# Filter stage: down rows and columns in float32 on four 64x64 tiles, with two banks in turn for the up rows

### What is the reference?

```python
def _upfirdn2d_sep(x, f, up, down, pad, gain):
    fr = f[::-1]                       # 12 taps
    xr = conv(x,  fr down the rows,    stride down, lhs_dilation up)
    xr = conv(xr, fr along the columns, stride down, lhs_dilation up)
    return xr * gain

y = _upfirdn2d_sep(x, up_filter, 2, 1, (11, 10, 11, 10), 4.0)   # 128x128 -> 266x266
y = y + bias[None, :, None, None]
y = where(y >= 0, y, y * 0.2) * sqrt(2)
y = clip(y, -256, 256)
y = _upfirdn2d_sep(y, down_filter, 1, 2, (0, 0, 0, 0), 1.0)      # 266x266 -> 128x128
x = x + conv0(gn(x));  x = x + y(gn(x))     # x: (8, 512, 128, 128) float32
```

### What was edited?

The down rows and the down columns become float32 matmuls on four tiles of 64x64 of the array: a chunk of 128 input rows is cut into two row tiles, each with only the 37 (or 32) output columns that its part of the band reaches, and the lower row tile writes one PSUM bank, the upper another. ScalarE and VectorE copy one half each, and VectorE adds the five columns in which the two overlap. The columns of the up pass are put in another order for this (up_p). The remainders take 128 partitions, two halves of 64. The output of each pair, not of each four images, is added to xh, in two parts and a remainder. The up rows of successive images go to banks 6 and 7 in turn. GpSimd no longer splits the remainder columns and rows into two parts. Several copies of the attention stage walk the same data with the pixel column innermost.

```diff
-        dz_ps = [ps[:, i, :] for i in (4, 5)]
+        dz_a = ps[:, 4, 0:4 * DA].rearrange("p (k h) -> p k h", h=DA)
+        dz_b = ps[:, 5, 0:4 * DB].rearrange("p (k h) -> p k h", h=DB)
+        o_a = ps[:, 4, OUT0:OUT0 + 2 * DA].rearrange("p (r w) -> p r w", w=DA)
+        o_b = ps[:, 5, OUT0:OUT0 + 2 * DB].rearrange("p (r w) -> p r w", w=DB)
...
-        s1_ps = ps[:, 6, :]
+        s1_ps = [ps[:, i, 0:UP] for i in (6, 7)]
...
# GpSimd
-                    nc.gpsimd.tensor_copy(high, whole).then_inc(s_ych, 1)
-                    nc.gpsimd.tensor_tensor(low, whole, high, ALU.subtract).then_inc(s_yq, 1)
+                    nc.gpsimd.tensor_copy(kept[:, i % HALF - 1:i % HALF + 1, :, :],
+                                          yb[:, (i - 1) % YRING:i % YRING + 1, :, 2 * P:UP]).then_inc(s_yq, 1)
...
# ScalarE
-                def down_high(g, p):
-                    act.activation(z1[:, p // 2, 0, p % 2 * 2:p % 2 * 2 + 2, :, :].rearrange("p r c h -> p (r c h)"),
-                                   dz_ps[p % 2], ACT.Copy).then_inc(s_zh, 1)
+                def copy_high(g, p):
+                    act.wait_ge(s_dz, PAIRS * g + p + 1)
+                    act.activation(z1[:, p % 2, :, DA:H], dz_b[:, :, DR:DB], ACT.Copy).then_inc(s_zh, 1)
...
# VectorE
-                def down_low(g, p):
-                    nc.vector.tensor_tensor(lo, dz_ps[p % 2], hi, ALU.subtract).then_inc(s_z1, 1)
-                def add_out(g, j, half, bank):
-                    nc.vector.tensor_tensor(v, bank, v, ALU.add).then_inc(s_o, 1)
+                def take_low(lp, rows=True, output=True):
+                    if rows:
+                        dve.wait_ge(s_dz, n + 1)
+                        nc.vector.tensor_copy(z1[:, lp % 2, :, 0:DA], dz_a).then_inc(s_za, 1)
+                    if output:
+                        nc.vector.tensor_tensor(v, o_a, v, ALU.add).then_inc(s_oa, 1)
+                def take_high(lp, rows=True, output=True):
+                    if rows:
+                        last = nc.vector.tensor_tensor(v, dz_b[:, :, 0:DR], v, ALU.add)
+                        if lp % PAIRS < PAIRS // 2:
+                            last = nc.vector.tensor_tensor(v, dz_r, v, ALU.add)
+                        last.then_inc(s_z1, 1)
+                    if output:
+                        nc.vector.tensor_tensor(v, o_b, v, ALU.add).then_inc(s_o, 1)
...
# TensorE
+                def quads(out, r, x, k, fresh):
+                    for c in range(2):
+                        for t, cols in enumerate(HALVES):
+                            for q, rows in enumerate(HALVES):
+                                n = slice(DR, DQ) if q == c == 0 else slice(0, DQ)
+                                w = slice(0, DA // 2) if q == c == 0 else slice(DA - DQ, DA) if q == 0 else slice(
+                                    c * DA // 2, c * DA // 2 + DQ)
+                                mm(out[q][cols, k, w], x(rows, c, t), dn_q[rows, n], fresh and c == 0, True, share=True)
...
-                                mm(o[:, 0:DA], x[:, 0, :], dn_t[:, DB - DA:DB], r == 0 and c == 0, True, share=True)
-                                mm(o[:, DB0:H], x[:, 1, :], dn_t[:], False, True, share=True)
+                            quads((dz_a, dz_b), r, lambda rows, cx, t: yb[rows, (2 * p + r) % YRING, cx,
+                                                                       t * P + c * HEAD:t * P + (c + 1) * HEAD],
+                                  2 * r + c, fresh and r == 0 and c == 0)
...
-                        mm3(o[:, 0:DA], *a, dn_2[:, 0, DB - DA:DB], dn_2[:, 1, DB - DA:DB], r == 0)
-                        mm3(o[:, DB0:H], *b, dn_2[:, 0, :], dn_2[:, 1, :], False)
+                    for r in range(2):
+                        quads((o_a, o_b), r, lambda rows, c, t: z1[rows, p % 2, 2 * r + c, t * HEAD:(t + 1) * HEAD], r, r == 0)
...
+                def down(g, j, p, par, after_first, remainder=None):
+                    n = PAIRS * g + p
+                    if after_first:
+                        pe.wait_ge(s_z1, n)
+                        pe.wait_ge(s_zh, n)
+                        if n > 1:
+                            pe.wait_ge(s_o, n - 1)
+                        down_columns(p - 1)
+                    down_rows(g, p, par, not after_first)
...
-                    mm3(bank[0:RR, 0:DA], *a, dn_2[:, 0, DB - DA:DB], dn_2[:, 1, DB - DA:DB], True)
-                    mm3(bank[0:RR, DB0:H], *b, dn_2[:, 0, :], dn_2[:, 1, :], False)
+                    mm(bank[:, 0:DN_A], a, dn_a[:], True, True, share=True)
+                    mm(bank[:, DN_B0:H], b, dn_b[:], False, True, share=True)
```

More of the change, by code:

```diff
@@ L35 @@
 REM = UP - 2 * P
-RR = IMG * REM
-DA, DB = 64, 69
+RROWS = HALF * REM
+DQ = 37
+DA = 64
+DB = 69
 DB0 = H - DB
 DR = 5
+DN_A, DN_B0 = 96, 27
+ZR0 = 272
+OUT0, OUTR0 = 288, 432
 SLOPE, CLAMP = 0.2, 256.0
@@ L150, in attention_then_filters @@
         t1 = sb("t1", [P, 2, 2, IMG, UP], fp16)
-        t1r = sb("t1r", [P, 2, 2, REM, IMG], fp16)
+        t1r = sb("t1r", [P, 2, 2, 2, HEAD], fp16)
         yb = sb("yb", [P, YRING, 2, UP])
[L153 to L158, removed]
+        yc = sb("yc", [P, 2, 2, 2, HEAD])
+        yr = sb("yr", [P, 2, UP])
+        yrb = sb("yrb", [P, 2, 2, HEAD])
+        z1 = sb("z1", [P, 2, 2 * 2, H])
+        zr = sb("zr", [P, H])
         t1b = [pw_[h][:, :].bitcast(fp16).rearrange("p (i u) -> p i u", i=HALF) for h in range(2)]
@@ L364, in _ @@
                 sp.dma_start(up_b[k, :, :], up_2[high, :, H:UP]).then_inc(s_pack, 16)
+            for to, frm in enumerate((0, 2, 1, 3)):
+                sp.dma_start(up_p[:, :, bass.ts(to, HEAD)], up_2[:, :, bass.ts(frm, HEAD)]).then_inc(s_pack, 16)
+            sp.dma_start(up_p[:, :, 2 * P:UP], up_2[:, :, 2 * P:UP]).then_inc(s_pack, 16)
+            sp.dma_start(dn_q[high, :], dn_q[low, :]).then_inc(s_pack, 16)
+            sp.dma_start(dn_r[high, :, :], dn_r[low, :, :]).then_inc(s_pack, 16)
+            sp.dma_start(dn_rs[high, :], dn_rs[low, :]).then_inc(s_pack, 16)
+            sp.dma_start(dn_a[low, 0:DQ - DR], dn_q[low, DR:DQ]).then_inc(s_pack, 16)
+            sp.dma_start(dn_a[high, DB0:DB0 + DQ], dn_q[low, :]).then_inc(s_pack, 16)
+            sp.dma_start(dn_b[low, 0:DQ], dn_q[low, :]).then_inc(s_pack, 16)
+            sp.dma_start(dn_b[high, H - DN_B0 - DQ:H - DN_B0], dn_q[low, :]).then_inc(s_pack, 16)
             def unit(u, more):
@@ L424, in store_last @@
                     c, stored = last_half[half]
-                    sp.wait_ge(s_o, 2 * NBAT * (u + 1) - 1 + half + OCREDIT)
+                    sp.wait_ge(s_or, NBAT * (u + 1))
                     sp.dma_start(out_row[u, :, c, :], xh[:, c, :]).then_inc(stored, 16)
@@ L765, in batch @@
                     for i in range(IMG):
+                        if i in (0, 2) and before(1):
+                            copy_high(g - 1, 2 + i // 2)
+                        if i in (4, 6):
+                            copy_high(g, i // 2 - 2)
                         act.wait_ge(s_yp, IMG * g + i + 1)
@@ L812, in filters @@
                 g = NBAT * (u + 1) - 1
+                for p in range(2, PAIRS):
+                    copy_high(g, p)
                 if more:
                     exp_block(u + 1, 0, 0)
-                down_high(g, 3)
-                remainder_high(g, zr_ps)
+                copy_remainder(g, last_zr_ps)
                 if more:
@@ L1188, in add_out, with images @@
-                def add_out(g, j, half, bank):
-                    dve.wait_ge(s_op, 2 * g + half + 1)
-                    v = xh[:, bass.ds(j * IMG + half * HALF, HALF), :].rearrange("p c w -> p (c w)")
-                    nc.vector.tensor_tensor(v, bank, v, ALU.add).then_inc(s_o, 1)
+                def images(lp):
+                    return xh[:, 2 * lp:2 * lp + 2, :]
+                def take_low(lp, rows=True, output=True):
+                    n = PAIRS * NBAT * u + lp
+                    if rows:
+                        dve.wait_ge(s_dz, n + 1)
+                        nc.vector.tensor_copy(z1[:, lp % 2, :, 0:DA], dz_a).then_inc(s_za, 1)
+                    if output:
+                        v = images(lp - 1)[:, :, 0:DA]
+                        nc.vector.tensor_tensor(v, o_a, v, ALU.add).then_inc(s_oa, 1)
@@ L1228, in batch @@
                             next_means(q, late)
-                        if before(1) and i in (0, 2):
-                            down_low(g - 1, 2 + i // 2)
-                        if i in (4, 6):
-                            down_low(g, i // 2 - 2)
-                        if i == IMG - 1 and not after(1):
-                            down_low(g, 2)
+                        lp = PAIRS * j + i // 2 - 2
+                        evict = i % 2 == 0 and lp >= 0
+                        if evict:
+                            take_low(lp, output=lp > 0)
+                        if i == 2:
+                            clip_remainder(g, par)
                         clip_image(g, i)
```

(106 more changed lines are left out.)

285 lines of the change are left out of this document (127 added, 158 removed).

### Where does the old version spend its time?

The page is one execution under the profiler, slowest core; times in us unless marked ns, Lnnn a source line. Parts: engine busy times, 40 slices in busy tenths (PEclk is TensorE's granted clock), DMA queues, the critical chain, the costliest instruction groups (busy, mean ns, idle before and its releaser), DMA issues.

```text
span 1722.5 us, 68186 instructions; the slowest of 8 cores (1708.4 to 1722.5 us)
## 1 busy us (share of the span) xinstructions
PE 1571.8 (91%) x28012; PEld 1190.6 (69%) x28012; DVE 1389.4 (81%) x3312; ACT 1378.2 (80%) x2857; POOL 1267.1 (74%) x2103
## 2 busy tenths in 40 slices
PE   0599989999999989999999998999999999999997
PEld 0365578888856568788776556888876655788886
DVE  5698888888788888888779787888867888778875
ACT  0489888888888978888778897888878798888885
POOL 3287878877567878787748787788865878887884
PEclk9999999999999999999999999999999999999999
DMA  8700025655610015556640001555653000233233
GB/s 244 184 2 3 27 70 144 166 149 143 166 51 2 3 36 139 140 150 163 159 126 2 2 27 43 159 142 152 163 137 92 2 3 2 62 90 94 75 93 83
DMA packets 181865, 158.83 MB, mean 92 GB/s; under 512 B 10932, under 2 KB 150196, under 8 KB 181556
## 3 DMA queue, kind: packets, MB, share of 16 engines
q1 hardware_dynamic: 180160, 154.06, 33.3%
q10 hardware_dynamic: 1396, 0.41, 0.2%
HBM read 71.71 MB, written 33.55 MB: 61 GB/s over the span
## 4 chain that ended last, share of the span: by engine, by line
PE 56%; DVE 14%; ACT 13%; issue 7%; SPq 4%; DMA 3%; POOL 3%; DVEq 0%; ACTq 0%; POOLq 0%
PE ps L1298 53%; DVE yb L299 4%; ACT pt L742 3%; DMA p<-t 3%; PE ps L1351 3%; SPq L334 2%; ACT t L746 2%; ACT t L692 2%; ACT yb L769 2%; DVE z L1182 1%; POOL xn L494 1%; DVE sth L1106 1%; ACT xn L750 1%; ACT p L707 1%; SPq L331 1%
## 5 line engine op out<-in xcount | busy, mean ns | idle before, releaser
L299 DVE TENSOR_SCALAR yb<-yb 128x532 f32<-128x532 f32 x512 | 288.2, 563 | 118.7 <-ACT yb L769 117.8
L769 ACT ACTIVATE yb<-ps,bias_b 128x532 f32<-128x532 f32 x512 | 360.4, 706 | 26.8 <-PE ps L1298 26.0
L566 POOL TENSOR_TENSOR t<-pt,t 128x266 f16<-128x266 f32 x360 | 266.8, 746 | 69.6 <-ACT t L746 67.9
L1298 PEld LDWEIGHTS ps<-dn_t,yb 128*64 128x64 f32 x8192 | 263.0, 137 | 56.7 <-issue 54.4
L1298 PE MATMUL ps<-dn_t,yb 128*64 128x64 f32 (+1 forms) x8192 | 299.8, 226 | 0.1
L1298 PE MATMUL ps<-up,xn 128*128 128x266 f16 x1536 | 255.6, 277 | 34.5 <-ACT t L746 13.1
L1298 PE MATMUL ps<-up_a,t 128*128 128x138 f16 x1920 | 253.6, 223 | 8.3 <-DMA p<-t 8.1
L1298 PE MATMUL ps<-up_b,p 128*128 128x138 f16 x1920 | 253.7, 223 | 0.0
L755 ACT ACTIVATE z<-ps 128x512 f16<-128x512 f32 x256 | 152.1, 594 | 103.6 <-PE ps L1298 103.5
L514 POOL TENSOR_TENSOR xh<-xh,pt 128x512 f32<-128x512 f32 x120 | 198.4, 1654 | 42.9 <-DVE pt L1011 41.0
L1182 DVE TENSOR_TENSOR z<-ps,z 128x512 f16<-128x512 f32 x256 | 175.1, 684 | 46.5 <-ACT z L755 41.0
(11 more groups left out here) (181 smaller groups left out, 3627.2 us busy)
## 6 DMA issues: line engine op xcount, KB each, us to landing
xc<-in_x SPq DMA_DIRECT2D x64, 512.0 KB, 5.1
p<-t SPq DMA_DIRECT2D x240, 133.0 KB, 2.7
xh<-in_x SPq DMA_DIRECT2D x60, 512.0 KB, 5.9
out<-xh SPq DMA_DIRECT2D x60, 512.0 KB, 3.4
t<-t SPq DMA_DIRECT2D x120, 133.0 KB, 2.6
xn<-in_x SPq DMA_DIRECT2D x8, 512.0 KB, 6.1
xh<-in_x SPq DMA_DIRECT2D x8, 256.0 KB, 3.1
out<-xh SPq DMA_DIRECT2D x8, 256.0 KB, 2.6
```

Source lines behind the costliest of these rows:

```text
L299: return nc.vector.tensor_scalar(v, v, CLAMP, -CLAMP, ALU.min, ALU.max)
L566: nc.gpsimd.tensor_tensor(t1[:, par, 1, i, :], t1w[n % 2], t1[:, par, 0, i, :], ALU.subtract).then_inc(s_t1, 1)
L769: act.activation(yb[:, i % YRING, :, :], y_ps[i % 2], ACT.Prelu, alpha=SLOPE, bias=bias_b[:, bass.ds(c0 + i, 1)]).then_inc(s_y, 1)
L1298: return nc.tensor.matmul(o, l, r, start=start, stop=stop, skip_group_check=share)
```

### How fast was the old version?

| | |
|---|---|
| time, median of 3 runs | 1723.01 us (1718.92 to 1727.25) |
| the profiled execution | 1724.32 us, span of its slowest core 1722.5 us |
| busy in the span | PE 1571.8 us (91%), PEld 1190.6 us (69%), DVE 1389.4 us (81%), ACT 1378.2 us (80%), POOL 1267.1 us (74%) |
| instructions on PE | 28012 |
| PE, down rows (dn_t, yb) | 8192 instructions |
| PE, down columns (dn, z) | 3072 instructions, 125.7 us busy |
| PE, up rows (up, xn) | 1536 instructions, 255.6 us busy, 34.5 us idle before them, 13.1 us of it for ACT |
| VectorE, low part of the down rows (L1182) | 256 instructions, 175.1 us busy |
| GpSimd, low part of the remainder columns (L531), 190 to 440 us | 54 instructions, 20.7 us busy, 383 ns each |

### Faster or slower?

The kernel now needs 16.1% more time.

The changed kernel takes 2001.4 us (median of 4 runs, 1992.72 to 2004.94) against 1722.4 us before: the ratio is 1.161, 95% interval 1.159 to 1.163, so it is 16% slower. The spans of its eight cores lie between 1968.3 and 1991.0 us, and their mean granted clock between 0.939 and 0.950, where it was 0.993 to 0.997 before.

What follows compares the result with a forecast made beforehand. TensorE was taken to set the pace of the filters, its saving of near 1 us a batch capped by VectorE at 0.4 us: 64 x 0.4 = 26 us, so 1697 us, between 1660 and 1740.

Steps and rivals of the forecast that it cites:

- The time of one small matmul: Filter stage, TensorE: about 11 ns an instruction, between 7.8 and 13.7 ns; TensorE loses near 1 us a batch.
- the bound: Filter stage, TensorE: at most 13.7 ns an instruction, 0.88 + 0.22 + 0.44 = 1.54 us a pair, against 1.63 before.
- the float32 remainder columns: Filter stage, TensorE: the remainder columns in fp32 give back some 0.25 us a batch of the saving.
- The second bank for the up rows: Filter stage: takes away part of TensorE's wait for ScalarE, some tenths of a microsecond a batch.
- VectorE's new work: Filter stage: copy and additions cost VectorE 5.2 us against 4.4 us a batch, so about 15.8 us of 17.
- VectorE's load caps TensorE's saving: Filter stage: VectorE limits what TensorE saves to 0.4 us a batch, 64 x 0.4 = 26 us.
- The strongest way to the other side: Filter stage: VectorE's chain stalls TensorE every pair, 0.4 us more a batch, 1749 us; slower by over 0.5% had 0.22.
- the chopped chain: Filter stage, VectorE: copy, two additions, then the columns that wait for them, stalling TensorE every pair; 0.4 us more a batch.

### Why was the prediction wrong?

The prediction was 1697 us, 26 us faster; the kernel takes 2001 us. The main cause of the measured outcome is that TensorE, which sets the pace of the filters, is stopped in two ways that have nothing to do with its arithmetic: it waits for VectorE's output additions (137 us against 11 us before), and it runs out of instructions (82 us against 10 us), because the change raises its weight loads and matmuls from 56,024 to 84,056. Behind such stops its clock falls to 1.2 GHz, which lengthened its busy time by 96 us against 6 us before. The changed kernel takes 2001.4 us; with VectorE's additions of the upper half moved ahead of its clip of the next image 1902.0 us; with half of the 64x64 matmuls left out, at nearly the same time on TensorE, 1898.7 us; with both 1784.2 us.

- **The time of one small matmul.** The prediction took 13.7 ns, read from the attention stage's group with 65 moving columns, as an upper bound, 1.54 us a pair of images, and then counted 11 ns because the new matmuls have 32 or 37. That was mis-sized twice. 32 weight loads of 64x64 take 0.56 us with 32 and 37 moving columns, as they do with 65, so the guess below the bound had no row behind it. And the bound was none: from the start of one group to the start of the next, the pair's 32 column instructions take 0.48 us, its 64 row instructions 0.94 and its eight remainder instructions 0.32, where the bound had 0.44, 0.88 and 0.22. That is 1.74 us, where the kernel before took 1.63. TensorE lost no work in the pairs, it got 0.11 x 256 = 28 us more, where the prediction had about 64 us less in all. The 0.25 us a batch that the float32 remainder columns were expected to cost was right: they took 0.37 us before and 0.64 after.
- **The second bank for the up rows.** Right: TensorE's wait for ScalarE's copies went from 13.1 us to 0.6 us.
- **VectorE's new work.** Right in size: the copy, the additions of 128 and 138 columns and the short ones take 421, 281, 291 and 168 to 192 ns, added up 332 us or 5.2 us a batch. The step that failed is the next one, that VectorE's load caps TensorE's saving, at 0.4 us a batch, a figure with no sum behind it. It weighed VectorE's busy time against a batch of 17 us (the trace of the kernel before has 15.9), and that busy time even fell, from 1389 to 1338 us: the short instructions overlap, and the clip of an image takes 499 ns where it took 563. What counts is when the last short addition ends. In VectorE's program it stands behind the clip of the next image. That clip waits for ScalarE, and ScalarE for TensorE's up columns of that image, and TensorE's next down columns wait for the addition. With the three instructions moved ahead of the clip, the waits fell from 137 to 41 us and the time by 99 us.
- **The strongest way to the other side.** The prediction named the chopped chain (copy, additions, then the columns that wait for them) and priced it at 1749 us, 26 us over the time before. For the chain alone that was near: with the instructions moved ahead of the clip 41 us of waits are left, 30 more than before the change. It did not name the clip in the middle of the chain, which holds the other 96 us, nor the low clock behind the waits. The order of VectorE's program against the order of TensorE's would have shown it.
- **The supply of instructions.** The prediction counted instructions only as time on the array. Half as many again had to be delivered, and the stops that result come in the middle of rows of matmuls, 252 instructions or a multiple of it apart, and end 1.3 to 1.7 us after a packet of instructions has landed. With half of the 64x64 matmuls left out, 59,480 loads and matmuls in all, they fell from 81.6 to 2.4 us. The bulk loads lengthen the stops but don't make them: with the loads of the later units cut to 64 KB the stops were still 57.9 us and the kernel took 1956.4 us (one execution).
- **The clock.** The prediction took it as given. Where the kernel before lost 6 us to it, this one loses 96 us, and the kernels with half of the 64x64 matmuls left out 75 to 100 us even with the stops for instructions gone.

What stays open: with both causes cut down the kernel still takes 61 us more than before. Waits of 55 us for the additions and 90 us of low clock are in its trace, but no run took them away. Its cores show what the clock is worth: all stand idle for 154 to 163 us, but the one with 89 us at the low level took 1732.5 us, the one with 203 us 1776.2 us. Half of those 203 us lie in two stretches of 41 and 61 us, in which TensorE was busy for 99 of 102 us; why the clock stayed low so long there was not found. That waiting brings the low clock is shown by where the clock falls; what each wait costs in this way is argued from the traces alone, as about half of the longer waits had no fall behind them. Why the stops for instructions come in runs was not tested. A batch of the changed kernel has 1050 loads and matmuls, 4.16 packets, so by an estimate the packet boundary comes back to the same place of a batch after some 6.3 batches or 128 us; within a filter part the runs stand about 105 to 130 us apart, which fits. The changed walks of the attention stage are seen only in the two traces, and cost nothing there.

### What carries over to other kernels?

When a change cuts large matmuls into many small ones, price a load and matmul pair by the nearest row with the same tile, even if that row has more moving columns (here 32 to 65 cost the same), and measure from the start of one group to the start of the next. Count the instructions too, and compare the instruction queue's packets before and after (here 223 and 333). Follow each new semaphore of the engine that sets the pace back through the program order of the engine that raises it; one instruction that itself waits for the pacing engine, placed ahead, turns spare capacity into idle time. An idle microsecond of TensorE may cost more than itself, because its clock can fall behind it.

### What did the runs show of the hardware?

- Four 64x64 tiles in turn take 14 to 15 ns a float32 load and matmul with 32, 37 or 65 moving columns (32 loads in 0.56 us); two of them take about twice that (16 in 0.46 us). So the moving columns don't set the pace here; that the weight loads do is argued, not shown. The Trainium skill, page "TensorE: Matmul & The Clock Gate", section "Back-to-back issue gap", states a floor of about 25 ns for a matmul of up to 64 columns; the groups on four tiles here run below it, and the measurement decides.
- TensorE's stops for instructions last up to 4.1 us with the bulk loads and up to 2.9 us with these cut to 64 KB, and end 1.3 to 1.7 us after a packet of 16.4 KB has landed. In the two kernels with half of the 64x64 matmuls left out and no filling, with 237 packets of instructions, none over 1 us is left on the slowest core; in the changed kernel with 333 there are 33.
- With 24 float16 matmuls put where TensorE stood idle in every second batch, a wait of 1.3 us moved to the other batch of each two, and the falls of the clock with it.
